# Relational products over 64-row halves, and projections spread over the steps of both attentions

### What does this kernel compute?

```python
x = layernorm(x + attn(x))            # 16 heads of 64, unit-norm q and k, one k/v head, 2 null keys, causal
# cross-attention
emb = concat([sin(mul), cos(mul)])    # mul = 100 * log-ratios of boxes, over 2 frequencies
g = relu(einsum('bnmd,hd->bhnm', emb, Wg) + bg)
q, k, v = x @ Wq.T + bq, ctx @ Wk.T + bk, ctx @ Wv.T + bv
mn = softmax(log(clip(g, 1e-6)) + q @ k / 8)
x = layernorm(x + (mn @ v) @ Wo.T + bo)
x = layernorm(x + tree_ffn(x))
```

### What was edited?

A relational product took one query tile and 32 keys: a bf16 product of 512 columns and two f32 products over all 128 rows of `feat`, 256 columns each. Now a block of 32 keys takes both query tiles at once: `kron` holds 8 keys instead of 16, and each f32 product takes 64 rows of `feat` and 128 columns, the two halves of the rows writing to two banks. These eight blocks move from the first attention's steps to its last step and the stretch behind it. The cross keys and values move into the steps 0 to 7 of the first attention, the last two of four query products into the second one, and both output projections are accumulated over the steps 8 to 10 and beyond. The next sequence's query projections move to steps 4, 5, 7 and 8 of the second attention. VectorE's `fractions` and ScalarE's sines move from the second attention and its end (from the setup, for the first sequence) into the first attention of the sequence that uses them; distances move from the first attention to the stretch behind it, and the last layer norm of a sequence into step 1 of the next one. The eviction of the transposed x1 goes from VectorE to ScalarE.

```diff
-        kron = sb("kron", [P, H, JB])
+        kron = sb("kron", [P, H, JB // 2])
...
+        USES = ([("a", 5)] + [("a", SPARE)] * 7
+                + [("v", 0), ("v", 1)] + [("v", 2)] + [("v", 5), ("v", 6)] + [("v", SPARE)]
+                + [("v", 2), ("v", 3)] + [("v", 0), ("v", 1)] + [("v", 5), ("v", 6)]
+                + [("a", SPARE)] + [("v", 2), ("v", 3)] + [("a", SPARE)] + [("v", 0), ("v", 1)]
+                + [("a", SPARE)] + [("v", 5), ("v", 6)] + [("a", SPARE)] * 2
...
 @@ tensor @@
-                    nc.tensor.matmul(o, lr_c[:, t * P:(t + 1) * P], lr_w[:, n * 512:(n + 1) * 512],
-                                     start=True, stop=False)
-                    for q in range(2):
-                        mm = nc.tensor.matmul(o[:, q * S:(q + 1) * S], feat[:, 2 * n + q, t * P:(t + 1) * P],
-                                              kron[:, :, :].rearrange("p h j -> p (h j)"), start=False, stop=(q == 1))
+                    def separable():
+                        for t in range(NT):
+                            for half in range(2):
+                                lo = n * 512 + half * S
+                                mm = nc.tensor.matmul(halves[half][:, t * S:(t + 1) * S], lr_c[:, t * P:(t + 1) * P],
+                                                      lr_w[:, lo:lo + S], start=(constant_first and t == 0), ...)
+                    def distances():
+                        for t in range(NT):
+                            for q in range(2):
+                                for half in range(2):
+                                    rows = slice(half * DH, (half + 1) * DH)
+                                    o = halves[half][:, t * S:(t + 1) * S].rearrange("p (h q j) -> p q h j", h=H, q=2)
+                                    mm = nc.tensor.matmul(o[:, q, :, :], feat[rows, 2 * n + q, t * P:(t + 1) * P],
+                                                          kron[rows, :, :], ...)
...
                 for s in range(STEPS):
                     if 1 <= s < CH:
                         scores1(b, s)
-                    relational(done)
                     if 2 <= s < CH + 2:
                         transposes(s - 2, 0)
-                    if G_STEPS[s] > 1:
-                        relational(done + 1)
+                    if s < 4:
+                        project(b, XK[s], xwk, s, ctx_t)
+                    elif s < CH:
+                        cross_values(s - 4)
+                    if s == CH:
+                        for c in range(3):
+                            first_out(c)
+                    if s == CH + 1:
+                        for c in range(3, 5):
+                            first_out(c)
+                    if s == CH + 2:
+                        relational(0, True)
+                        first_out(5)
                     if s >= 3:
                         values(s - 3, 0)
...
+                first_out(6)
+                relational(1, True)
+                first_out(7)
...
+                relational(2, True)
+                relational(3, False)
+                relational(4, True)
                 pe.wait_ge(s_x1, b + 1)
...
+                relational(5, True)
+                pe.wait_ge(s_ring_a, taken(b, X1T))
+                project(b, XQ[0], xwq, 0, xc_t)
+                relational(6, True)
+                project(b, XQ[1], xwq, 1, xc_t)
+                relational(7, True)
...
                 for s in range(STEPS):
                     if s < CH:
                         scores2(s)
-                    if s < 3:
-                        cross_values(s + 1)
+                    if s < 2:
+                        project(b, XQ[s + 2], xwq, s + 2, xc_t)
+                    if not last and s == 1:
+                        kv(b)
+                    if 2 <= s < CH + 2:
+                        transposes(s - 2, CH)
                     if not last:
+                        if s == 3:
+                            tokens_t(b)
+                        if s == 4:
+                            queries(b, 0)
                         if s == 5:
-                            kv(b)
+                            keys_t(b)
+                            queries(b, 1)
+                        if s == 7:
+                            queries(b, 2)
+                        if s == 8:
+                            queries(b, 3)
...
 @@ vector, first attention @@
-                    relational(done)
+                    if s == 1 and b >= 1:
+                        normalise([x2[:, NT * (b - 1) + t, :] for t in range(NT)], x1).then_inc(s_seq, 1)
...
-                        if s in FLOOR_STEPS:
-                            distance_floor(b, FLOOR_STEPS.index(s))
+                    if s == 2:
+                        log_widths(b - 1, then)
+                    if 3 <= s < 7:
+                        fractions(b - 1, s - 3, then)
+                    if s == 7 and not last:
+                        geometry(b, then)
...
 @@ scalar, first attention and behind it @@
+                    if s < 4:
+                        keys(s)
+                    elif s < CH:
+                        cross_values(s - 4)
+                    if s == CH:
+                        sine(0)
+                        sine(1)
+                    if s == CH + 1:
+                        sine(2)
+                        sine(3)
...
-            sines(-1)
```

More of the change, by code:

```diff
@@ L492, in values, with cross_values, project_out, first_out @@
                     mm.then_inc(s_pv, 1)
-                done = 0
+                def cross_values(u):
+                    t, n = u // 2, u % 2
+                    o = use(b, XV[u])
+                    for k in range(KD):
+                        mm = nc.tensor.matmul(o, ctx_t[:, k, t * P:(t + 1) * P], xwv[:, k, n * 512:(n + 1) * 512],
+                                              start=(k == 0), stop=(k == KD - 1))
+                    mm.then_inc(s_ring, 1)
+                def project_out(o, w, c, nulls):
+                    for t in range(NT):
+                        mm = nc.tensor.matmul(o[:, t * D:(t + 1) * D], o_t[:, c, t * P:(t + 1) * P], w[:, c, :],
+                                              start=(c == 0 and t == 0), stop=(c == CH - 1 and t == NT - 1 and not nulls))
+                    return mm
+                def first_out(c):
+                    pe.wait_ge(s_ot, b * CH + c + 1)
+                    project_out(bank_of(OUT1), wout, c, True)
+                pe.wait_ge(s_ctx, 16 * b + 16)
                 for s in range(STEPS):
@@ L514, in body @@
                 mm.then_inc(s_ring, 1)
[L516 to L528, removed]
-                pe.wait_ge(s_ring_v, taken(b, PNT))
[L530 to L533, removed]
+                first_out(6)
+                relational(1, True)
+                first_out(7)
+                pe.wait_ge(s_ring_v, taken(b, PNT))
+                for t in range(NT):
+                    mm = nc.tensor.matmul(bank_of(OUT1)[:, t * D:(t + 1) * D], pn_t[:, t, :], vw[:, :], start=False,
+                                          stop=(t == NT - 1))
+                mm.then_inc(s_ring, 1)
+                relational(2, True)
+                relational(3, False)
+                relational(4, True)
                 pe.wait_ge(s_x1, b + 1)
@@ L541, in body @@
                 mm.then_inc(s_ring, 1)
[L542 to L557, removed]
+                relational(5, True)
[4 more added lines that the diff above has]
+                relational(7, True)
                 def scores2(p):
                     i = CH + p
+                    if p == 0:
+                        pe.wait_ge(s_ring_a, taken(b, XQ[0]))
+                        pe.wait_ge(s_ring_v, taken(b, REL[6] + 1))
+                    if p == 2:
+                        pe.wait_ge(s_ring_a, taken(b, XQ[1]))
+                    if p == 4:
+                        pe.wait_ge(s_ring_a, taken(b, XQ[3]))
                     if p >= 2:
@@ new lines, in body @@
+                        if s == 7:
+                            queries(b, 2)
+                        if s == 8:
+                            queries(b, 3)
+                        if s == 9:
+                            query_norms(b)
+                        if s == 10:
+                            norms_t(b)
+                    if s == CH:
+                        pe.wait_ge(s_ring_a, taken(b, XQ[3] if last else QRY[2]))
+                        for c in range(3):
+                            second_out(c)
@@ L587, in body @@
+                    if s == CH + 1:
+                        for c in range(3, 5):
+                            second_out(c)
+                    if s == CH + 2:
+                        second_out(5)
                     if s >= 3:
                         values(s - 3, CH)
[L589 to L594, removed]
@@ L595, in body @@
-                if not last:
[L596 to L607, removed]
@@ L837, in take_probs, with relational @@
```

(132 more changed lines are left out.)

154 lines of the change are left out of this document (70 added, 84 removed).

### Where does the old version spend its time?

The page is one execution under the profiler, slowest core; times in us unless marked ns, Lnnn a source line. Parts: engine busy times, 40 slices in busy tenths (PEclk is TensorE's granted clock), DMA queues, the critical chain, the costliest instruction groups (busy, mean ns, idle before and its releaser), DMA issues.

```text
span 1296.2 us, 18037 instructions
## 1 busy us (share of the span) xinstructions
PE 1166.9 (90%) x6465; PEld 806.5 (62%) x6465; DVE 834.5 (64%) x1988; ACT 643.0 (50%) x1526; POOL 343.2 (26%) x443
## 2 busy tenths in 40 slices
PE   4169989989998999899989998998999889999997
PEld 3046666756675667576657766675667556666665
DVE  5976787586858685876697587857662722424343
ACT  2456566556656665567556556656553512221211
POOL 0722235133404340533144224414340500000000
PEclk9579999999999999999999999999999989999999
DMA  7110000000010000000100100010003000000000
GB/s 254 36 53 20 26 9 1 28 17 10 1 29 17 10 3 26 26 1 21 25 9 2 28 18 9 1 28 10 1 2 130 5 1 0 17 1 17 1 17 17
DMA packets 14770, 29.95 MB, mean 23 GB/s; under 512 B 4762, under 2 KB 8602, under 8 KB 13082
## 3 DMA queue, kind: packets, MB, share of 16 engines
q1 hardware_dynamic: 14682, 28.81, 7.1%
HBM read 25.03 MB, written 3.77 MB: 22 GB/s over the span
## 4 chain that ended last, share of the span: by engine, by line
PE 63%; DVE 24%; issue 5%; POOL 4%; ACT 2%; SPq 1%; DMA 1%; POOLq 0%; DVEq 0%
PE psS L365 11%; PE psS L660 7%; PE psO L685 6%; PE psO L491 6%; PE psT L473 5%; PE psO L454 5%; PE psS L602 4%; PE psS L521 4%; DVE ee L902 4%; DVE nmx L893 4%; POOL ee L1338 3%; DVE g L844 3%; PE psO L552 2%; PE psS L566 2%; PE psS L436 2%
## 5 line engine op out<-in xcount | busy, mean ns | idle before, releaser
L1338 POOL TENSOR_TENSOR ee<-ee,rec 128x512 f32<-128x512 f32 (+1 forms) x256 | 236.7, 935 | 257.3 <-DVE rec L906 257.3
L1181 ACT ACTIVATE ee<-psS,sbias,q_r 128x130 f32<-128x130 f32 (+1 forms) x256 | 127.7, 512 | 102.7 <-DVE sbias L825 102.7
L1227 ACT ACTIVATE ee<-psS,nmx 128x256 f32<-128x256 f32 x256 | 100.3, 475 | 93.7 <-DVE nmx L893 93.7
L491 PE MATMUL psO<-pt,v 128*64 128x256 f32 (+1 forms) x1024 | 129.1, 374 | 6.8 <-ACT pt L1169 5.7
L473 PE MATMUL psT<-ident,ee 128*128 128x128 f32 x896 | 125.7, 281 | 7.5 <-POOL ee L1338 7.4
L473 PEld LDWEIGHTS psT<-ident,ee 128*128 128x128 f32 x896 | 100.6, 143 | 50.3 <-POOL ee L1338 28.9
L1294 ACT ACTIVATE g<-psS,inb 128x512 f32<-128x512 f32 x64 | 43.7, 687 | 168.5 <-DVE g L1057 151.5
L660 PE MATMUL psS<-g,w_a 128*128 128x512 f32 x256 | 116.6, 598 | 0.8 <-ACT g L1284 0.8
L454 PE MATMUL psO<-kron,feat 128*128 128x256 f32 x448 | 115.9, 381 | 0.0
L685 PE MATMUL psO<-w_b,g 128*128 128x256 f32 x512 | 115.6, 379 | 0.0
L893 DVE TENSOR_REDUCE nmx<-psS 128x4 f32<-128x1024 f32 x64 | 78.1, 1221 | 50.1 <-PE psS L566 48.9
(11 more groups left out here) (179 smaller groups left out, 2017.1 us busy)
## 6 DMA issues: line engine op xcount, KB each, us to landing
w_b<-lr_d SPq DMA_DIRECT2D x24, 192.0 KB
inb<-in_x SPq DMA_DIRECT2D x8, 256.0 KB, 2.7
inb<-in_x_t SPq DMA_DIRECT2D x8, 256.0 KB, 2.7
inb<-in_box_i SPq DMA_DIRECT2D x8, 256.0 KB, 3.5
inb<-in_ctx_t SPq DMA_DIRECT2D x8, 256.0 KB, 2.8
w_a<-in_w_in SPq DMA_DIRECT2D x1, 2048.0 KB, 8.2
w_b<-in_w SPq DMA_DIRECT2D x1, 2048.0 KB, 12.7
out<-g SPq DMA_DIRECT2D x16, 128.0 KB, 1.8
```

What stands on the lines that cost most here:

```text
L491: mm = nc.tensor.matmul(o, lhs, rhs, start=(j == 0), stop=(j == NT - 1))
L1181: nc.scalar.activation(ee[:, s % 3, t, hh, 0:n], psS[:, 2 * (s % 2) + hh, lo:lo + n], ACT.Exp, bias=sbias[:, s, j:j + 1], scale=q_r[:, t, ...
L1227: nc.scalar.activation(ee[:, i % 3, t, hh, NULLS:NULLS + S], psS[:, 2 * (i % 2) + hh, t * S:(t + 1) * S], ACT.Exp, bias=nmx[:, i, j:j + 1] ...
L1338: return nc.gpsimd.tensor_tensor(dst, ee[:, i % 3, t, :, lo:lo + n], rec[:, i, 2 * t:2 * t + 2].unsqueeze(2).broadcast_to([P, 2, n]), ALU. ...
```

### How fast was the old version?

| | us |
|---|---|
| median of 3 runs (lowest, highest) | 1299.56 (1299.21, 1300.26) |
| the profiled execution: time, span | 1298.39, 1296.2 |
| busy: PE, PEld, DVE, ACT, POOL | 1166.9, 806.5, 834.5, 643.0, 343.2 |
| granted clock, mean | 0.973 |
| one sequence, from one `scores1(b, 0)` to the next (439.76 to 562.18) | 122.42 |

### What happened to the run time?

The kernel now needs 6.6% more time.

The kernel takes 1385.93 us (median of 4 runs, 1381.67 to 1388.81) against 1299.91 us before: 1.0659 times as long, 95% interval 1.0628 to 1.069. The profiled execution took 1384.28 us, its span is 1382.5 us.

The account below looks back on a forecast made before the run. The prediction took TensorE to bound the kernel where the change acts. It summed 1299.6 - 32 (relational products) - 12 (sines) - 16 (queries) + 16 (fractions on VectorE) = 1255 us, range 1225 to 1287 us.

Parts of the forecast that it names:

- TensorE bounds the kernel: Where the change acts, TensorE is busy 38.95 of 41.3 us (first attention), all of 25.1 (between), 30.7 of 34.2 (second).
- No new wait between the attentions: Between the attentions VectorE's sixteen evictions and TensorE's work are about even, near 16 us each; no new wait of size.
- The relational products: TensorE, per block of 32 keys: about 1.65 us against 2.16 us, saving 4 us a sequence, 32 us in all.
- The sines' wait of 13.1 us in the setup: The sines leave the setup, where TensorE waited for them once; counted as a gain of 12 us.
- The queries spread over the second attention: They fill gaps in the second attention, worth some 2 us a sequence, 16 us.
- The pipeline and the lighter steps behind should absorb most; I count 2 us a sequence: First attention, steps 3 to 6: VectorE 5.9 us against TensorE 4.4, four times 1.5 us; loss counted as 16 us.
- The forecast's way to the other side: Half-row passes save nothing; fractions' 6 us a sequence exposed, with 2 us of eviction waits; near 1310 us; slower 0.10.

### Why the forecast of 1255 us was wrong

The forecast was 1255 us, the kernel took 1385.93 us. The main cause: VectorE's fractions (the scaling and rounding of the box features, four parts a sequence) were moved into steps 3 to 6 of the first attention, where they stand ahead of the next step's maxima. This attention grew from 45.9 to 56.1 us. With the fractions' arithmetic left out it took 46.7 us, and the kernel 1314.61 us: 71 of the 86 us lost. The second cause is the new order of work in the second attention.

- That TensorE bounds the kernel was right of the stretch between the attentions (busy 18.41 of 18.41 us) and no longer right of the first attention: there TensorE was busy 48.65 of 56.12 us, where before the change it was busy 43.56 of 45.91. No new wait between the attentions was right too, though TensorE had 18.4 and VectorE 12.6 us of work there and not 16 each.
- The relational products were forecast at 1.65 us a block of 32 keys instead of 2.16, a gain of 32 us. The timeline shows 1.63 us (bf16 part at 524.56, next product at 526.19), and with full-row products in the new order the kernel took 1423.11 us, 37 us more. The term held. The Trainium skill, TensorEngine Tiling (Array Packing), Key Properties, states of tiles of the array: "Different tiles can execute LdWeights and Matmul in parallel". Sixteen 128-column half-row passes in 1.09 us, 0.068 us each, against 0.215 us for a 256-column full-row pass, of which half is 0.107, agree with it.
- The sines' wait of 13.1 us in the setup was forecast to give 12 us. The wait is gone, and the first sequence's first attention grew by only 0.9 us (57.45 to 58.38) where the middle ones' grew by 10.2 to 11.4. But that attention began later, at 64.2 us instead of 61.1, and at 64.2 to 69.2 us in the seven traces of kernels in the new order. That leaves some 6 to 7 us of relief in this trace, and 1 to 2 us with the latest start; why the start came later is open.
- The queries spread over the second attention were forecast to fill its gaps, 16 us. With the new order there, gaps grew: idle time rose from 5.0 to 11.2 us a sequence. Two orders did it. On TensorE the transposes went ahead of the values' product, a change for which the forecast had no term; with the values' product ahead again, and nothing else changed, the kernel gained 21 us, the largest part of it (7.3 us) in the last sequence's second attention, and on average under 1 us in a middle one's. In the middle ones ScalarE waited for the next queries' product before it copied the probabilities, and TensorE for that copy before the values' product. With ScalarE's copy also put ahead of the queries' evictions, and the fractions spread over eight steps, the second attention of the middle sequences fell from between 57.2 and 60.5 us to between 52.8 and 54.4 us; before the change it took 51.0 to 51.4.
- The step that failed: "The pipeline and the lighter steps behind should absorb most; I count 2 us a sequence". It put a step with fractions at 5.9 us on VectorE against 4.4 on TensorE, 6 us over in four steps. Nothing was absorbed: the four steps took 26.9 us, and 17.4 us without the arithmetic, a loss of 9.4 us. VectorE's own work, 5.6 us a step, accounts for 5.0 of them. In two of the four parts a rounding instruction took 1.30 instead of 0.43 us beside GpSimd's multiplications, as none did before the change: 1.7 us. In the other two steps VectorE waited 1.37 and 1.28 us for the values' product before its fractions could begin, the second time because TensorE ran slower by then: 2.7 us. Scores may run only two steps ahead of the exponentials, and maxima, exponentials, reciprocals, GpSimd's scaling and the transposes form one chain, so each of these came through to TensorE.
- On TensorE the same 9.4 us, against the kernel without the arithmetic, show as 5.7 us of idle time (1.8 to 7.5) and 3.7 us of longer work (44.93 to 48.65) at a granted clock of 0.94 instead of 1.00: behind an idle stretch of 2.78 us four products took 3.47 instead of 1.88 us. The forecast had no term for the clock.
- Crowding was less than half of the 71 us. Cut into twelve pieces over eight steps, the same work gave 1355.87 us: 30 us back, 41 us still lost. The amount alone does not explain what is left: VectorE was busy 35.4 us in the first attention before the change, 37.2 after it, 36.6 with the pieces. Most of the idle time that is left (3.4 of 4.2 us a sequence) is two waits for GpSimd, whose 1.04 us multiplication took 2.0 us beside a scaling piece.
- Before the change two of the four parts stood between the attentions and two in steps 8 and 9 of the second one. Between the attentions VectorE was busy 13.5 of 25.1 us, fractions included, and TensorE was busy throughout. With the fractions back in those places the new kernel was not run, so what their move alone cost stays open, up to the 71 us.
- The balance of one sequence: TensorE's idle time rose by 11.3 us (7.4 to 18.7), its busy time fell by 2.0 (115.05 to 113.04). At a granted clock of 1.00 throughout, a sequence before the change (its fifth and sixth) was busy 113.55 us, and one after it without the fractions 107.93 us: 5.6 us of work were saved and 5.1 given back at the lower clock.

The forecast's way to the other side named the exposed fractions, at 6 us a sequence, with 2 us of waits and nothing saved in the products. It had no lower clock, no wait for GpSimd and nothing for the order of the second attention. Its own terms add up to 1299.6 - 12 - 16 + 8 x 8 = 1335.6 us and not to the 1310 it gave, and the kernel lay 50 us above even that.

### What carries over to other kernels?

Before work is moved into a software-pipelined loop, sum each engine's own instructions in one step: if the sum passes the step's length on the busiest engine, count the whole excess, once for every step, unless the trace shows the pipeline deeper than that. Here that gave 5 of 9.4 us; the rest came from where the extra stood: behind a copy that waits for TensorE, ahead of the next maxima, and beside GpSimd's work. An engine with 60% busy time overall may have none free at that place. And put each engine's interleaved extra behind what the loop itself waits for: a wait in an extra holds up everything behind it in that stream. On ScalarE this order was tried, and the second attention fell from 58.1 us to between 52.8 and 54.4 us; on VectorE it was not.

### What did the runs show of the hardware?

- A short idle stretch can cost twice. After waits of 2.78 and 2.83 us the next products ran at about half speed for some us: eight transposes took 1.97 us where they take 1.09 at the full clock.

```profile
560.51 1.97 PE L496 MATMUL psT<-ident,ee 128*128 128x128 f32 x8 [2.83 <-POOL ee L1417]
...
565.98 1.09 PE L496 MATMUL psT<-ident,ee 128*128 128x128 f32 x8 [0.47 <-POOL ee L1417]
```

It does not always. With the fractions left out, two middle sequences had the same 12.59 us of idle time in the second attention; one kept the full clock, the other was granted 0.92 and took 5.0 us longer (windows view):

```profile
511.30:568.49 57.19, 44.60 (x301) 31.37 (x297) 40.33 (x111) 30.63 (x71) 19.40 (x19) 1.00 0.09 22
633.61:695.78 62.17, 49.58 (x301) 35.01 (x297) 39.38 (x111) 30.74 (x71) 19.22 (x19) 0.92 0.07 20
```

- VectorE and GpSimd held each other up here, with all operands in SBUF. VectorE's rounding instruction (L818) took 1.30 us beside GpSimd's multiplications (18 of 64 times) and 0.43 us without them; before the change all 64 took 0.426 to 0.429 us. A GpSimd multiplication of 4 columns took 1.22 instead of 0.20 us in the same stretch:

```profile
494.80 0.20 POOL L1417 TENSOR_TENSOR pn<-ee,rec 128x4 f32<-128x4 f32 x1 [5.12 <-DVE rec L904]
494.95 0.61 POOL L1417 TENSOR_TENSOR ee<-ee,rec 128x256 f32<-128x256 f32 x1
495.52 1.22 POOL L1417 TENSOR_TENSOR pn<-ee,rec 128x4 f32<-128x4 f32 x1
496.70 1.03 POOL L1417 TENSOR_TENSOR ee<-ee,rec 128x512 f32<-128x512 f32 x1
```

The Trainium skill, SBUF — State Buffer, section "SBUF: two separate sides", states that the port pair which the two engines share is "an exclusive lock, not a bandwidth split", held by a GpSimd instruction, or by a VectorE one in a two-port mode or with two SBUF inputs (then only against a GpSimd one that reads SBUF). By that rule one instruction waits for the whole of the other, and these rows agree: the 4-column multiplication starts at 495.52 and ends at 496.74, as VectorE's scaling (495.41 to 496.69) ends, and the 1.30 us rounding starts at 496.72 and ends at 498.02, 0.3 us behind the 1.03 us multiplication that starts at 496.70.
